# Graph network on one core: three of 64 source tiles by one-hot products, phase ends by count, node sum on two engines

### What is the reference?

```python
h = jnp.maximum(_layernorm(x, axis=-1), 0.0)
node_feat = _mlp(h, W_node, ...)            # _mlp: relu(x @ W + b), then batch norm over the rows
edge_feat = _mlp(edge_attr, W_edge, ...)
row, col = src, dst
message = _mlp(jnp.concatenate([h[row], h[col], edge_feat], axis=1), W_msg, ...)
x = x + segment_sum(message, col, N) + node_feat
h = jnp.maximum(_layernorm(x, axis=-1), 0.0)
for W, b in ((W1, b1), (W2, b2)):
    # deg = segment_sum(ew, col, N) + 1, dinv = rsqrt(deg), norm = dinv[row] * ew * dinv[col]
    hw = h @ W
    h = jax.nn.relu(segment_sum(hw[row] * norm[:, None], col, N) + hw * (dinv * dinv)[:, None] + b)
x = x + h
```

### What was edited?

The last three tiles of a turn (`LATE`) are no longer gathered. VectorE compares their source numbers with the node numbers of 49 blocks of 128 nodes, seven blocks in every second quad; TensorE multiplies each 128 x 128 one-hot block by the block's rows, held as three bf16 parts side by side (288 columns); VectorE adds the parts into the gather buffer. The parts are made in the first phase, and the banks come from the edge product and the sums, which now have one bank each instead of two. The eight filler products at the head of a turn are left out. Three phase ends hand over by a count instead of a barrier. In the phase between, ScalarE takes part of the node sum, and two groups of the layer norm come from VectorE to ScalarE.

```diff
+LATE = 3
+LATE_EDGES = LATE * P
+TURN_BATCHES = NB // BATCH
+BATCH_GROUPS = tuple(range(1, 2 * TURN_BATCHES, 2))
+LATE_BANKS = (1, 5, 7)
...
-def end_phase(nc, k):
+def end_phase(nc, k, once=True):
     nc.gpsimd.sem_clear(range(k.phase_sems[0].num, k.phase_sems[-1].num + 1))
-    nc.all_engine_barrier()
+    if once:
+        k.phases_done += 1
+        nc.gpsimd.sem_inc(k.phase_over, 1)
+        for eng in (nc.sync, nc.tensor, nc.scalar, nc.vector):
+            eng.wait_ge(k.phase_over, k.phases_done)
+    else:
+        nc.all_engine_barrier()
...
@@ first_phase, gpsimd
-            pool.wait_ge(edge_part, 1)
-            pool.tensor_tensor(k.w_edge[:, :], k.w_edge[:, :], k.w_edge_parts[:, 0, :], ALU.subtract).then_inc(edge_rest, 1)
-            pool.tensor_tensor(k.edge_raw, k.edge_raw, k.edge_parts[:, 0, :], ALU.subtract).then_inc(edge_rest, 1)
-            link(pool.memset(k.aggT[:, :], 0.0))
...
@@ first_phase, scalar
+            act.wait_ge(part_done, NS * NG)
+            for g in range(NG + 1):
+                if g < NG:
+                    t = group(g)
+                    after(act, first_ready, g - 1)
+                    act.copy(first_in_bank(k, g), k.rows[:, t[0]:t[-1] + 1, :]).then_inc(rows_copied, 1)
+                    act.wait_ge(node_rows, g + 1)
+                    act.copy(first_part(k, g, 0), k.rows[:, t[0]:t[-1] + 1, :]).then_inc(first0_done, 1)
+                if g > 0:
+                    act.wait_ge(first_rest, g)
+                    act.copy(first_part(k, g - 1, 1), first_in_bank(k, g - 1)).then_inc(first1_done, 1)
...
@@ first_phase, vector
-            dve.wait_ge(edge_part, 2)
-            dve.tensor_tensor(k.w_edge[:, :], k.w_edge[:, :], k.w_edge_parts[:, 1, :], ALU.subtract).then_inc(edge_rest, 1)
-            dve.tensor_tensor(k.edge_raw, k.edge_raw, k.edge_parts[:, 1, :], ALU.subtract).then_inc(edge_rest, 1)
+            for i in range(2):
+                dve.wait_ge(edge_part, i + 1)
+                dve.tensor_tensor(k.w_edge[:, :], k.w_edge[:, :], k.w_edge_parts[:, i, :], ALU.subtract)\
+                   .then_inc(edge_rest, 1)
+                dve.tensor_tensor(k.edge_raw, k.edge_raw, k.edge_parts[:, i, :], ALU.subtract).then_inc(edge_rest, 1)
...
+                    rows = first_in_bank(k, g)
+                    dve.wait_ge(rows_copied, g + 1)
+                    dve.wait_ge(first0_done, g + 1)
+                    dve.tensor_tensor(rows, rows, first_part(k, g, 0), ALU.subtract).then_inc(first_rest, 1)
+                if g > 0:
+                    dve.wait_ge(first1_done, g)
+                    dve.tensor_tensor(first_part(k, g - 1, 2), first_in_bank(k, g - 1), first_part(k, g - 1, 1),
+                                      ALU.subtract).then_inc(first_ready, 1)
...
+def first_in_bank(k, g):
+    n = len(group(g))
+    return k.bank[4 + g % 2][:, 0:n * D].rearrange("p (t d) -> p t d", t=n)
+
+def first_part(k, g, s):
+    t = group(g)
+    return k.first_parts[:, t[0]:t[-1] + 1, s, :]
...
@@ MessagePass
+    def tiles(self, q):
+        return TQ - LATE if self.hot and q == QR - 1 else TQ
...
@@ MessagePass.tensor: edge, sums
-            pe.wait_ge(self.edge_relu, nth(it * QR + q - 2))
-            pe.matmul(k.bank[q % 2][0:D, :], k.w_edge_stack[:, :],
+            pe.wait_ge(self.edge_relu, nth(it * QR + q - 1))
+            pe.matmul(k.bank[0][0:D, :], k.w_edge_stack[:, :],
...
-            pe.wait_ge(self.sum_done, nth(n - 2))
+            pe.wait_ge(self.sum_done, nth(n - 1))
...
+        def blocks(it, i):
+            pe.wait_ge(self.blocks_built, it * TURN_BATCHES + i + 1)
+            for b in range(BATCH):
+                block = i * BATCH + b
+                for j in range(LATE):
+                    if block == 0:
+                        pe.wait_ge(self.rows_moved, nth(it * LATE + j - LATE))
+                    ins = pe.matmul(k.bank[LATE_BANKS[j]][:, 0:NS * D], k.late_blocks[i % 2][:, b, j * P:(j + 1) * P],
+                                    k.first_parts[:, block, :, :].rearrange("p s d -> p (s d)"),
+                                    start=(block == 0), stop=(block == NB - 1))
+            ins.then_inc(self.blocks_used, 1)
...
-            busy_products(pe, k, REWARM)
+            if not self.hot:
+                busy_products(pe, k, REWARM)
             for q in range(1, QR if last else QR + 1):
                 if not last or q + 1 < QR:
                     edge(it, q + 1)
                 message(it, q)
+                if self.hot and q in BATCH_GROUPS:
+                    blocks(it, BATCH_GROUPS.index(q))
                 sums(it, q - 1)
...
@@ MessagePass.vector
                     targets_by_node(it, q + 1)
+                if self.hot and (q + 1) % QR in BATCH_GROUPS:
+                    build(it + q // QR, BATCH_GROUPS.index((q + 1) % QR))
                 add_rows(it, q)
+                if self.hot and q == QR - 2:
+                    move(it)
...
+        def build(it, i):
+            dve.wait_ge(self.blocks_used, nth(it * TURN_BATCHES + i - 2))
+            if i == 0:
+                dve.wait_ge(self.src_turned, it + 1)
+            for b in range(BATCH):
+                block = i * BATCH + b
+                ins = dve.tensor_scalar(k.late_blocks[i % 2][:, b, :], k.src_rows[:, 0, 0:LATE_EDGES],
+                                        k.node_cols[:, block:block + 1], None, ALU.is_equal)
+            ins.then_inc(self.blocks_built, 1)
+
+        def move(it):
+            dve.wait_ge(self.blocks_used, nth(it * TURN_BATCHES + TURN_BATCHES - 1))
+            for j in range(LATE):
+                parts = k.bank[LATE_BANKS[j]][:, 0:NS * D].rearrange("p (s d) -> p d s", s=NS)
+                dve.tensor_reduce(k.gathered[:, TR - LATE + j, :], parts, AX.X, ALU.add).then_inc(self.rows_moved, 1)
...
@@ between_phase
+            act.activation(k.rows[0:D, 0:NB, :].rearrange("p b d -> p (b d)")[:, 0:N - SHARE], k.aggT[0:D, SHARE:N],
+                           ACT.Copy, accum_out=c[:, 23:24]).then_inc(half_summed, 1)
...
-            link(dve.tensor_reduce(c[:, 16:17], k.aggT[0:D, 0:N], AX.X, ALU.add))
+            link(dve.tensor_reduce(c[:, 16:17], k.aggT[0:D, 0:SHARE], AX.X, ALU.add))
+            dve.wait_ge(half_summed, 1)
+            link(dve.tensor_tensor(c[:, 16:17], c[:, 16:17], c[:, 23:24], ALU.add))
```

More of the change, by code:

```diff
@@ L59 @@
 ORDER = list(range(PER_HOT + 1)) + [NGQ] + list(range(PER_HOT + 1, NGQ)) + [NGQ + 1]
+LATE = 3
[3 more added lines that the diff above has]
+LATE_BANKS = (1, 5, 7)
+assert LATE < TQ and BATCH_GROUPS[-1] < QR - 2
 NS = 3
@@ L107, in allocate @@
     k.hot_more = sb("hot_more", [P, BATCH, QE], BF16)
-    k.src_land = sb("src_land", [P, HOT, QE], I32)
     k.src_rows = sb("src_rows", [P, HOT, QE], I16)
@@ L116, in allocate @@
     k.xs = sb("xs", [P, NB, D])
-    k.nfT = sb("nfT", [P, NROWS])
+    nodes = sb("nodes", [P, NB * NS * D // 2])
+    k.nfT = nodes[:, NB * NS * D // 2 - NROWS:]
+    k.first_parts = nodes[:, :].bitcast(BF16).rearrange("p (b s d) -> p b s d", b=NB, s=NS)
     k.aggT = sb("aggT", [P, NPAD])
@@ L128, in allocate @@
     k.rel_clip = sb("rel_clip", [QB, 2, QE], BF16)
-    k.rel_far = sb("rel_far", [QB, 2, QE])
+    far = sb("far", [P, 2, QE])
+    k.rel_far = far[0:QB, :, :]
+    k.src_land = far[:, :, :].bitcast(I32)
     k.base_q = sb("base_q", [QB, 2])
@@ L188, in allocate @@
     k.hot_blocks = (view([BATCH, QE], BF16), k.hot_more)
+    k.late_blocks = (k.hot_more[:, :, 0:LATE_EDGES], k.rows[:, :, :].rearrange("p b d -> p (b d)")[:, 0:BATCH * LATE_EDGES // 2]
+                     .bitcast(BF16).rearrange("p (b e) -> p b e", b=BATCH))
     k.mix = k.h
@@ L197, in allocate @@
     k.base_tab = nc.dram_tensor("base_tab", [2, QB], F32).ap()
-PHASE_SEMS = 94
+PHASE_SEMS = 104
 def named(nc, k, *names):
@@ L265, in _ @@
             sp.wait_ge(stored, 16)
-    end_phase(nc, k)
+    end_phase(nc, k, once=False)
 def affine(dve, link, k, o, what):
@@ L327, in first_phase @@
              "edge_stat", "edge_var", "edge_root", "shift_ready", "shift_done", "w3e_ready", "buffers_ready",
-             "outside_set", "rows_counted", "stash_turns", "stash_staged")
+             "outside_set", "rows_counted", "stash_turns", "stash_staged", "rows_copied", "first0_done", "first_rest",
+             "first1_done", "first_ready")
     sems = named(nc, k, *names)
@@ L337, in first_phase @@
      edge_stat, edge_var, edge_root, shift_ready, shift_done, w3e_ready, buffers_ready,
-     outside_set, rows_counted, stash_turns, stash_staged) = sems
+     outside_set, rows_counted, stash_turns, stash_staged, rows_copied, first0_done, first_rest,
+     first1_done, first_ready) = sems
     p2_stored, landed = (p2_stored0, p2_stored1), (stack_landed0, stack_landed1)
@@ L439, in _ @@
             link(pool.memset(k.ones[:, :], 1.0))
-            for t in (k.aff_lhs[:, :, :], k.nfT[D:P, :]):
-                link(pool.memset(t, 0.0))
-            link(pool.memset(k.nfT[D:D + 1, :], 1.0))
```

(114 more changed lines are left out.)

### Where does the old version spend its time?

How to read it: one execution, slowest core, us unless ns; L and a number is a source line. 1 busy time by engine, 2 the same in 40 slices (tenths; PEclk the granted TensorE clock), 3 DMA queues, 4 the chain that set the end, 5 groups by cost and what they waited for, 6 DMA issues and landing times. The chain is left out here.

```text
span 3149.6 us, 62599 instructions
## 1 busy us (share of the span) xinstructions
PE 2706.3 (86%) x19052; PEld 2193.1 (70%) x19052; DVE 1898.9 (60%) x5946; ACT 640.3 (20%) x1293; POOL 2233.0 (71%) x2341
## 2 busy tenths in 40 slices
PE   5555679999999966999989998897989999899996
PEld 4411469898899955777777777776777777677775
DVE  6566544445544547666666666665666666666665
ACT  3166444345444533200000000003000000000000
POOL 4777777776777743777777777773777777777773
PEclk9955675556555767999999999997998999899997
DMA  5434443334433422222222222222222222222222
GB/s 147 119 109 116 129 110 98 90 98 104 109 97 90 122 54 58 50 45 46 46 49 46 46 46 49 47 43 64 46 45 48 45 45 45 47 45 45 45 45 50
DMA packets 166887, 218.86 MB, mean 69 GB/s; under 512 B 101434, under 2 KB 108062, under 8 KB 166638
## 3 DMA queue, kind: packets, MB, share of 16 engines
q0 software_dynamic: 75088, 122.83, 18.8%
q1 hardware_dynamic: 91566, 94.61, 10.3%
q10 hardware_dynamic: 112, 0.22, 0.0%
HBM read 191.27 MB, written 26.22 MB: 69 GB/s over the span
## 5 line engine op out<-in xcount | busy, mean ns | idle before, releaser
L1138 POOL DMA_INDIRECT gathered<-gather_tab,src_stage x1456 | 1403.2, 964 | 554.1 <-issue 552.9
L777 POOL DMA_INDIRECT gathered<-gather_tab,src_stage x832 | 792.7, 953 | 277.3 <-issue 248.8
L1232 PE MATMUL bank<-work 128*128 128x288 bf16 x5096 | 754.3, 313 | 87.9 <-DVE work L1273 87.9
L1232 PEld LDWEIGHTS bank<-work 128*128 128x128 bf16 x5096 | 539.3, 108 | 263.9 <-DVE work L1273 50.7
L1232 PE MATMUL bank<-work,hot_more 128*128 128x288 bf16 x5096 | 657.8, 286 | 0.8
L1232 PEld LDWEIGHTS bank<-work,hot_more 128*128 128x128 bf16 x5096 | 497.1, 100 | 120.1 <-DVE gathered L1282 3.4
L942 PE MATMUL bank<-w3e,work 128*128 128x96 f32 x1664 | 441.2, 407 | 0.0
L942 PEld LDWEIGHTS bank<-w3e,work 128*128 128x128 f32 x1664 | 394.0, 291 | 45.2 <-issue 39.6
L1247 PEld LDWEIGHTS bank<-work,gathered 128*96 128x96 f32 x3328 | 321.8, 164 | 127.1 <-issue 68.2
L1247 PE MATMUL bank<-work,gathered 128*96 128x42 f32 x3328 | 335.4, 253 | 85.0 <-DMA gathered<-gather_tab,src_stage 66.1
L1273 DVE TENSOR_SCALAR hot_more<-src_rows,node_cols 128x512 bf16<-128x512 int16 x1274 | 400.7, 383 | 7.1 <-issue 6.8
(11 more groups left out here) (170 smaller groups left out, 2111.2 us busy)
## 6 DMA issues: line engine op xcount, KB each, us to landing
gathered<-gather_tab,src_stage POOLq DMA_INDIRECT x2288, 2.5
work<-rel_tab SPq DMA_DIRECT2D x52, 512.0 KB
work<-edge_tab SPq DMA_DIRECT2D x104, 144.0 KB
src_land<-in_src_by_quad SPq DMA_DIRECT2D x56, 256.0 KB, 3.4
stash_tab<-gathered POOLq DMA_DIRECT2D x13, 768.0 KB, 4.6
gathered<-stash_tab SPq DMA_DIRECT2D x13, 768.0 KB
gather_tab<-rows SPq DMA_DIRECT2D x36, 192.0 KB
work<-p_tab SPq DMA_DIRECT2D x208, 23.6 KB
```

The lines of the kernel that those rows point to most:

```text
L777: pool.indirect_dma_start(k.gathered[:, t, :], None, k.gather_tab, bass.IndirectOffsetOnAxis(ap=k.src_stage[:, t:t + 1], axis=0)).then_inc ...
L1138: pool.indirect_dma_start(k.gathered[:, t, :], None, k.gather_tab, bass.IndirectOffsetOnAxis(ap=k.src_stage[:, t:t + 1], axis=0))\
L1232: ins = pe.matmul(k.bank[2 + j][:, 0:NS * D], k.hot_blocks[i % 2][:, b, j * P:(j + 1) * P], k.parts[:, block, :, :].rearrange("p s d -> p ...
```

### What were the times without the change?

| what | value |
|---|---|
| median of 3 runs | 3166.92 us (3165.51 to 3175.9) |
| the profiled execution's own time | 3151.48 us |
| its span | 3149.6 us |
| TensorE (PE) busy, mean granted clock | 86%, 0.807 |
| GpSimd (POOL) busy | 71% |
| VectorE (DVE) busy | 60% |
| ScalarE (ACT) busy | 20% |
| message pass gathers | 832, first start 64.4 us, last start 1147.8 us |
| GCN gathers | 1456, 1219.5 us to 3105.1 us |

### What was predicted before the run?

GpSimd's gathers and TensorE at half clock, about 61 us a turn each, were taken to bound the message pass; 3167 - 49 + 15 + 5 - 8 = 3130 us, range 3095 to 3185.

### Did it help?

Faster: a run takes 2.8% less time than it did.

The changed kernel takes 3075.7 us (median of 4 runs, 3062.72 to 3079.38) against 3171.41 us before in the same session. The ratio is 0.9724, 95% interval 0.9683 to 0.9765: faster, by 95.7 us between the medians where 37 us had been forecast. The profiled executions have spans of 3149.6 and 3072.8 us, 76.8 us apart; what follows explains these. (The times of the kernel before range over 28 us from run to run, and its profiled execution, at 3151.48 us, was faster than any of them, so the medians lie further apart than the profiled pair.)

What follows compares the result with a forecast made beforehand.

Steps and rivals of the forecast that it cites:

- the gathers: Message pass, GpSimd: 3 gathers fewer in each of 13 turns, 39 x 1.25 us, take 49 us off.
- the clock: Message pass, TensorE: the change pays if full clock holds for about nine tenths of its work; dense products should hold it.
- the granted 0.60: TensorE before the change: after a stretch only 8.59 of 10 us busy, the clock was 0.60 and then 0.50.
- 5 us for falls of the clock: Message pass, TensorE: the clock falls at some gather waits, costing 5 us.
- 15 us for the longer first phase: First phase: 39 ScalarE copies, 20 us, plus VectorE work taken from GpSimd, part hidden by gathers; 15 us lost.
- 8 us at phase ends and for the node sum: Phase ends and node sum: cheaper phase ends and the shared sum give back some 8 us.

### Why was the prediction wrong?

The forecast was 3130 us: 49 us off GpSimd, 15 us lost in a longer first phase, 5 us lost to falls of TensorE's clock, 8 us won at phase ends and in the node sum. Measured were 3075.7 us, a ratio of 0.9724 (0.9683 to 0.9765).

**The main cause** is the message pass, and it needs both halves of the change. In each of the pass's 13 turns three gathers fewer shorten GpSimd's work, and the one-hot products keep TensorE at 2.4 GHz (granted 1.00 from 400 us to the pass's end, before mostly 0.50). With the message pass alone put back (48 gathers a turn, no one-hot products), the phase after it opened 55.6 us later and the kernel took 3128.3 in place of 3055.5 us. With the fewer gathers but only a seventh of the products, the clock fell to between 0.50 and 0.94 and that phase opened 34.5 us later, although work was left out; with all products but 48 gathers it opened 44.3 us later at clocks of 0.89 and more. Each engine was a limit just behind the other.

**Right: the gathers.** GpSimd was read as busy without a break, 1.25 us for each gather and only 17.7 us of waits, so 39 gathers were priced at 49 us. With all products kept and the 39 gathers issued again, the kernel took 43.3 us longer. The price holds only beside the products, as the forecast said: with a seventh of them the fewer gathers saved 21 us.

**Right: the clock.** It was named as the condition, about nine tenths of the work at full clock, with the dense bursts to hold it. They held it. (One row was read a little off: the granted 0.60 belongs to the stretch itself that was 8.59 of 10 us busy; the stretch after it had 0.50.)

**Wrong: 5 us for falls of the clock.** There were none: every 100 us of the pass from 400 us on shows 1.00. The sum took it that faster products would leave TensorE idle at gather waits; in fact its 56.4 us a turn and GpSimd's 57 (an estimate: 45 x 1.25 us and about 1 us of staging) met, and neither VectorE nor ScalarE shows a wait for a gather from 360 to 1100 us.

**Wrong: 15 us for the longer first phase.** The 39 ScalarE copies that make the bf16 parts were priced one behind the other, with part of them hidden. The pass began on TensorE at 366.7 in place of 364.2 us, 2.5 us later. The step that failed is the guess of how much hides: the edge statistics behind the copies began 7.7 us later but ended only 3.1 us later, as they wait for their table loads anyway (TensorE waited 90.3 us for them after the change, 98.4 before). In other traces with the same first phase the pass began as late as 373.8 us; that would be 9.6 us, still short of 15.

**Wrong in size: 8 us at phase ends and for the node sum.** At three phase ends the engines now wait for a count that GpSimd raises, in place of a barrier of all engines; what the barriers cost was put into the sum without a row. In the trace before, the gaps at the three ends were 9.4, 9.6 and 13.1 us, which bounds the gain at 32 us; they became 5.25 and twice 2.0. With barriers put back in the changed kernel it lost 24.3 us by the medians, and these gaps grew by 21.6. The node sum went from 6.65 to 3.16 us plus 0.2 to join the halves, as thought.

In the profiled pair, 76.8 us apart, the 40 us beyond the forecast gain of 37 lie as follows. The first phase gives 12.5 us and the phase ends and the node sum 18 (26.1 against 8). The pass itself, from its first edge product to its last sum, gained 59.8 us where the sum had 49 less 5 for the clock: 16 us more. Of these, 5 are the clock's and up to 6.8 are GpSimd's waits for VectorE (17.7 us before, 10.9 after); the rest is not placed. Some 7 us went the other way, in the GCN gathers, where two traces of the changed kernel differ by 24 us.

**A lead that was worth little.** GpSimd's first gather came 15.8 us earlier, which the forecast did not see. It looks like a gain, but with the earlier work on GpSimd put back the first gather came 22 us later and the phase after the pass opened 3.3 us later by the trace: GpSimd had used its lead to wait for VectorE, 21.9 us in place of 4.0. The medians of that comparison lie 13.7 us apart, on two chips and with ratios whose intervals overlap; whether a few more us belong to the lead is open.

### What carries over to other kernels?

When two engines share a limit, price a change by what is left when both have moved: here fewer gathers with a seventh of the dense products saved 21 us, the dense products without fewer gathers 11, both together 56. Look at TensorE's granted clock before counting its busy share as full, since added dense products can pay for themselves. And read the idle time ahead of the first instruction of each phase: three barriers cost some 22 us here.

### What did the runs show of the hardware?

A long GpSimd instruction can hold a VectorE instruction up until it ends, and on through the next one. In the trace before, VectorE in order of time, then GpSimd:

```profile
30.25 1.05 DVE L292 TENSOR_SCALAR gathered<-xs,scale,shift 128x96 f32<-128x96 f32 x4 [0.26 <-PE bank L471]
32.76 12.69 DVE L292 TENSOR_SCALAR gathered<-xs,scale,shift 128x96 f32<-128x96 f32 x4 [1.46 <-PE bank L471]
```
```profile
33.59 6.47 POOL L446 TENSOR_TENSOR work<-work 128x3328 f32<-128x3328 f32 x1
40.01 5.33 POOL L447 MEMSET aggT<- 128x6292 f32 x1
```

Four instructions that take 1.05 us together took 12.69 us, from GpSimd's first long instruction to the end of its second (45.34 us); one lasted 12158 ns. In the changed kernel, without this GpSimd work, the longest was 330 ns. Two GpSimd fills of 5.32 us each had done the same earlier in the trace before: four such instructions took from 9.83 to 16.50 us, and the second fill ended at 16.37. The Trainium skill's page "SBUF — State Buffer", section "Who interferes with whom", says that VectorE in a two-port mode and GpSimd take a shared pair of ports as an exclusive lock, and the loser is blocked, not slowed. The trace agrees that VectorE was held and not slowed; in which mode it ran is not shown. With the GpSimd work put back the 12.7 us stretch came back too. The table that the gathers read was ready at 63.2 us before and at 47.5 after the change.

The granted clock was at 0.50 in stretches in which the trace before shows TensorE 100% busy: mostly products of 42 and 96 columns with a weight load each, 54 records in 10 us. With 21 products of 288 columns added in seven of a turn's 16 quads (groups of four tiles), and the eight filler products left out, it stayed at 1.00 for 700 us; with 3 in place of the 21 it was between 0.50 and 0.94.
